# A decoder layer in one launch: order of the last head's output products, the first loads, the shared weights' loads and the first routed product

### Which function is being tuned?

```python
def attn(x):                      # 16 heads of 128, causal
    q, k, v = split(layernorm(x) @ w_qkv)
    sim = tanh(q @ k.T / sqrt(128) / 50) * 50
    o = softmax(causal(sim)) @ v
    return (o * sigmoid(layernorm(x) @ w_gates)) @ w_out

x = x + attn(x)
# token-number experts: 4 experts, chosen by the token's id; Wg = Wu = Wd = ctx_2048
h = layernorm(x)
x = x + where(expert_of(ids) == e, (silu(h @ ctx[e].T) * (h @ ctx[e].T)) @ ctx[e].T)
# 8 routed experts (top 2, inner width 352) and a shared one (704)
h = layernorm(x)
x = x + (silu(h @ sg.T) * (h @ su.T)) @ sd.T + sum_top2(w_e * ((silu(h @ g_e.T) * (h @ u_e.T)) @ d_e.T))
```

### What does the change do?

1. `TAIL_BANKS`, `last_y`, `x_step` and TensorE's tail: the last head's fourth output product comes behind the first token-number down product (and goes to bank 1 in place of bank 7); VectorE's `sum_keys` of the last head moves behind the first activation product, and the `y_add`s are dealt out anew.
2. V's first quarter is loaded third, ahead of x's tiles 2 and 3; GpSimd's subtraction for it waits for the first two normalized tiles.
3. The shared weights' twelve loads are each cut into two halves (24 loads).
4. The first routed up product comes one chunk earlier in the shared expert's last down product.

```diff
@@ -314,7 +314,7 @@
             return XT if g == ETILES - 1 else YB
 
         TURNED_FROM = 4
-        TAIL_BANKS = ((0, 1, 2, 3), (1, 2, 3, 7))
+        TAIL_BANKS = ((0, 1, 2, 3), (1, 2, 3, 1))
         X_FIRST, LAST_AT = 7, 3
 
         def third_bank(u):
@@ -337,7 +337,7 @@
 
             return min(TB + max(u - 1, 0), U)
 
-        SH_PIECES = 2 * KC + 4
+        SH_PIECES = 2 * (2 * KC + 4)
         E_ROWS, E_AHEAD = 4, 6
         LAST_PARTS = ((0, SEQ), (SEQ, SEQ), (2 * SEQ, 2 * P))
         PRE_SLOTS = [u for u in range(HEADS + 2, U) if u % TB != 1][:PRE_JOBS]
@@ -451,10 +451,19 @@
             def load_ct(e):
                 sp.dma_start(plain(store[:, e, :, :, :].rearrange("p l k n -> p l (k n)")), pre_parts[:, :, e * KC * D:(e + 1) * KC * D]).then_inc(S["ct_loaded"], 16)
 
-            for i in range(TB):
+            def load_x(i):
                 sp.dma_start(resid[:, i, :], xv[:, i, :]).then_inc(S[f"x_tile{i}"], 16)
-            for k in range(KC):
+
+            def load_first_v(k):
                 sp.dma_start(wv_raw[:, k, :], wv_in[0][:, k, :]).then_inc(S[f"wv_first{k}"], 16)
+
+            load_x(0)
+            load_x(1)
+            load_first_v(0)
+            load_x(2)
+            load_x(3)
+            for k in range(1, KC):
+                load_first_v(k)
             sp.dma_start(wqk_raw[:, :, :, :], wqk_in[0]).then_inc(S["wqk_loaded"], 16)
             sp.dma_start(wg_raw[:, :, :], wgates).then_inc(S["wg_loaded"], 16)
             sp.dma_start(ids[:, :], token_ids).then_inc(S["ids_loaded"], 16)
@@ -672,6 +681,7 @@
                 low(pre_raw[:, :], pre_split[:, 0, :], pre_split[:, 1, :], "pre_hi", j + 1, "pre_lo")
 
             rsqrt(0, *FIRST_GROUPS[0])
+            pool.wait_ge(S["xn_ready"], 2)
             low_v(0, 0)
             rsqrt(1, *FIRST_GROUPS[1])
             low_v(0, 1)
@@ -750,7 +760,9 @@
             for n, (to, part, first) in enumerate(pieces):
                 pool.wait_ge(S["x_xT_ready"], n + 7)
                 flat = plain(to.rearrange("p k n -> p (k n)"))
-                nc.gpsimd.dma_start(flat, pre_parts[:, part, first:first + flat.shape[1]]).then_inc(S["sh_loaded"], 16)
+                half = flat.shape[1] // 2
+                for at in (0, half):
+                    nc.gpsimd.dma_start(flat[:, at:at + half], pre_parts[:, part, first + at:first + at + half]).then_inc(S["sh_loaded"], 16)
 
             def gather_x(t):
                 if t >= 2:
@@ -1517,17 +1529,15 @@
             o_low(U - 1)
             for i in range(TB):
                 y_add(U - 2, i, TAIL_BANKS[0][i])
-            sum_keys(U - 1)
-
-            def fourth_y():
-                y_factors(U - 1)
-                dve.wait_ge(S["y_ready"], TB * U)
-                y_add(U - 1, TB - 1, TAIL_BANKS[1][TB - 1])
-
-            step("x", 0, first=True, between=fourth_y)
-            for i in range(TB - 1):
-                y_add(U - 1, i, TAIL_BANKS[1][i])
-            step("x", 1)
+
+            def last_y():
+                for i in range(1, TB):
+                    y_add(U - 1, i, TAIL_BANKS[1][i])
+
+            step("x", 0, first=True, between=lambda: sum_keys(U - 1))
+            y_factors(U - 1)
+            y_add(U - 1, 0, TAIL_BANKS[1][0])
+            step("x", 1, between=last_y)
             turn_rows_x(1, 1)
             ln_stats_x(0, TB // 2)
 
@@ -1971,9 +1981,10 @@
                 up("x", g, [matrix(g)], False)
                 if rows_next:
                     transpose_rows_x(rows_next)
+                down("x", g - 1, *matrix(g - 1), second, (lambda: transpose_act_last("x")) if last else None)
                 if not second:
                     pe.wait_ge(S["y_added"], TB * (U - 1) + 1)
-                down("x", g - 1, *matrix(g - 1), second, (lambda: transpose_act_last("x")) if last else None)
+                    output(U - 1, TB - 1, TAIL_BANKS[1][TB - 1])
                 if not last:
                     transpose_act("x", g)
 
@@ -1984,11 +1995,8 @@
             pe.wait_ge(S["y_added"], TB * (U - 2))
             up("x", 0, [matrix(0)], True, to=X_FIRST)
             transpose_rows_x(1)
-            for i in range(TB):
-                if i < TB - 1:
-                    pe.wait_ge(S["y_added"], TB * (U - 2) + TAIL_BANKS[1][i] + 1)
-                if i == TB - 1:
-                    pe.wait_ge(S["x_act"], 1)
+            for i in range(TB - 1):
+                pe.wait_ge(S["y_added"], TB * (U - 2) + TAIL_BANKS[1][i] + 1)
                 output(U - 1, i, TAIL_BANKS[1][i])
             transpose_act("x", 0)
             x_step(0, 1, second=False, rows_next=2)
@@ -2106,7 +2114,7 @@
                 if t == TILES - 3:
                     between[4] = slot_table
                 if t == TILES - 1:
-                    between = {2: first_rows_e, SC - 1: first_up_e}
+                    between = {2: first_rows_e, SC - 2: first_up_e}
                 down_s(t, between)
             e_step(0, 0, first=True)
             pe.wait_ge(S["s_y_out"], TILES)
```

### What did one profiled run look like?

One profiled execution on the slowest core, in us unless ns is written; L12 is line 12 of the kernel. 1 busy time (PEld: TensorE's weight loads), 2 busy tenths in 40 slices (PEclk: granted clock), 3 DMA queues, 4 the chain that ended last, 5 costly groups with the idle time before them and its releaser, 6 DMA issues.

```text
span 1584.3 us, 23799 instructions
## 1 busy us (share of the span) xinstructions
PE 1556.4 (98%) x7776; PEld 1332.5 (84%) x7777; DVE 1040.2 (66%) x2230; ACT 583.0 (37%) x997; POOL 447.3 (28%) x378
## 2 busy tenths in 40 slices
PE   7999999999999999999999999999999999999996
PEld 6888888888888888888888887888888889999995
DVE  4898887788877788887787778655663572222221
ACT  4454443444444334344334334333111323233232
POOL 4445332234223234222233221103200003333342
PEclk9999999999999999999999999999999999999998
DMA  8786664677876786875686776466631036778743
GB/s 297 281 306 230 229 213 150 235 279 275 303 269 228 258 304 251 302 293 220 243 313 249 295 298 257 140 202 206 231 100 47 7 123 210 234 195 270 208 86 40
DMA packets 105812, 351.70 MB, mean 222 GB/s; under 512 B 11056, under 2 KB 31536, under 8 KB 100208
## 3 DMA queue, kind: packets, MB, share of 16 engines
q1 hardware_dynamic: 92688, 312.63, 54.7%
q0 software_dynamic: 13024, 37.79, 10.2%
HBM read 227.18 MB, written 123.19 MB: 221 GB/s over the span
## 4 chain that ended last, share of the span: by engine, by line
PE 93%; DVE 4%; DMA 1%; POOL 1%; issue 1%; ACT 1%; POOLq 0%; SPq 0%; ACTq 0%; DVEq 0%
PE bank L366 30%; PE bank L368 30%; PE bank L367 29%; PE bank L1946 1%; PE bank L2067 1%; POOL store L660 0%; DMA rows<-x_rows,ids_e 0%; DMA wv_raw<-wv_in 0%; PE bank L2024 0%; DMA out<-x_early,ids_e 0%; DVE place_hot L1628 0%; DVE tile_vals L1638 0%; DVE resid L1272 0%; DVE resid L1464 0%; PE bank L1746 0%
## 5 line engine op out<-in xcount | busy, mean ns | idle before, releaser
L701 POOL TENSOR_TENSOR probs<-probs,causal 128x256 f32<-128x256 f32 x126 | 90.2, 737 | 409.9 <-ACT probs L879 409.9
L368 PE MATMUL bank<-store,wqk 128*128 128x512 f32 x512 | 202.1, 395 | 0.0
L367 PE MATMUL bank<-store,wqk 128*128 128x512 f32 x512 | 201.8, 394 | 0.0
L366 PE MATMUL bank<-store,wqk 128*128 128x512 f32 x512 | 201.7, 394 | 0.0
L1272 DVE SCALAR_TENSOR_TENSOR resid<-bank,factor,resid 128x512 f32<-128x512 f32 x256 | 189.2, 741 | 1.3 <-PE bank L368 1.1
L660 POOL TENSOR_TENSOR pre_split<-pre_raw,pre_split 128x1528 fp32r<-128x1528 f32 x34 | 120.3, 3539 | 141.5 <-ACT pre_split L841 141.5
L877 ACT ACTIVATE probs<-bank 128x512 f32<-128x512 f32 x189 | 85.9, 529 | 131.3 <-PE bank L368 131.3
L368 PEld LDWEIGHTS bank<-store,wqk 128*128 128x128 f32 x512 | 96.0, 188 | 22.8
L367 PEld LDWEIGHTS bank<-store,wqk 128*128 128x128 f32 x512 | 96.1, 188 | 20.8
L366 PEld LDWEIGHTS bank<-store,wqk 128*128 128x128 f32 x512 | 96.0, 188 | 19.8
L1303 DVE TRANSPOSE_TENSOR_REDUCE bank<-probs 128x16 f32<-128x512 f32 (+3 forms) x256 | 108.4, 491 | 0.0
(11 more groups left out here) (333 smaller groups left out, 3920.3 us busy)
## 6 DMA issues: line engine op xcount, KB each, us to landing
pre_parts<-pre_split SPq DMA_DIRECT2D x34, 1528.0 KB, 6.5
wqk<-wqk_parts SPq DMA_DIRECT2D x96, 512.0 KB, 3.6
pre_raw<-pre SPq DMA_DIRECT2D x34, 764.0 KB, 7.8
store<-wv_parts SPq DMA_DIRECT2D x12, 2048.0 KB, 9.0
wo<-wo_parts SPq DMA_DIRECT2D x48, 512.0 KB, 6.8
expert_w<-pre_parts SPq DMA_DIRECT2D x8, 2816.0 KB, 11.7
wqk_parts<-wqk SPq DMA_DIRECT2D x16, 1024.0 KB, 5.1
expert_w<-pre_parts SPq DMA_DIRECT2D x8, 1536.0 KB
```

The costliest lines, as they stand in the source:

```text
L366: nc.tensor.matmul(out_ap, a_hi, b_hi, start=first, stop=False)
L367: nc.tensor.matmul(out_ap, a_hi, b_lo, start=False, stop=False)
L368: return nc.tensor.matmul(out_ap, a_lo, b_hi, start=False, stop=last)
L701: nc.gpsimd.tensor_tensor(diagonal, diagonal, causal[:, :, :], ALU.mult).then_inc(S["masked"], 1)
```

### How fast was the old version?

| | |
|---|---|
| time, median of 3 (lowest, highest) | 1588.45 us (1587.54, 1589.22) |
| profiled execution: its own time, its span | 1586.04 us, 1584.3 us |
| TensorE busy (matmul) | 1556.4 us, 98% |
| VectorE / ScalarE / GpSimd busy | 1040.2 / 583.0 / 447.3 us |
| granted TensorE clock, mean | 0.997 |
| chain that ended last, TensorE's share | 93% |

### What happened to the run time?

The kernel needs nearly the same time, 0.15% less.

Over 22 runs each, the kernel before took 1587.77 us (median) and the changed one 1585.12 us: 2.65 us less, ratio 0.9985 with a 95% interval of 0.9979 to 0.9991, or 1.4 to 3.3 us. The profiled execution of the changed kernel took 1585.03 us, with a span of 1583.3 us.

What follows compares the result with a forecast made beforehand. TensorE was taken to bound the kernel. Gains of 1.3 us (tail), 0.4 (load order), 0.4 (routed product) and nothing (halved loads) summed to 2.1 us, 1588.45 to 1586.3, range 1584.4 to 1588.0.

Steps and rivals of the forecast that it cites:

- The tail: End of attention: TensorE's 1.16 us wait before the fourth output product goes, no new wait; 1.3 us saved, with the pipeline fill.
- The load order: Start: V's first quarter lands 1 to 2 us sooner, x's tiles 2 and 3 later; gain 0.4, from -0.3 to 1 us.
- 0.3 us to spare: Start: margin by which the statistics of x's tile 2 stand ahead of the first normalization on VectorE.
- slow case: Start: late x tiles cost 0.7 us, which with delayed gathers gives about 1589.4 us; chance of slower 0.04.
- The routed up product: Hand-over to the routed experts: the displaced triple fills TensorE's waits of 0.24 and 0.38 us; 0.4 us saved.
- The halved shared loads: Shared weights' loads: cutting them in halves touches no wait of TensorE, so nothing gained.
- the premise: Whole kernel: TensorE bounds it, idle stretches sum to a few microseconds, only opening or closing such a gap moves the end.
- the way to the slower side: End of token-number stage: twelve more DMA issues on GpSimd push gathers some 2 us; with late x about 1589.4; chance 0.04.

### Why the prediction came out within its range, and where a step missed

The prediction was 1586.3 us, a gain of 2.1 from a kernel before of 1588.45 us (three runs). Measured was 1585.12, a gain of 2.65 us (1.4 to 3.3) from 1587.77 (22 runs), so 0.7 us of the distance between 1586.3 and 1585.12 is the number it started from. The main cause of the gain is the tail of attention: TensorE's wait of 1.16 us ahead of the fourth output product is gone, and the stretch around it is 1.24 us shorter. Two of the prediction's four terms missed, in opposite directions, so that the sum came out nearer than its terms did. That was luck.

**The tail, 1.3 us forecast: right.** The argument was that TensorE idles 1.16 us because VectorE runs the last head's key sums ahead of the first activation product, and that VectorE would have the first addition ready in time for the moved output product. Cut out of the traces, the stretch from the token-number stage's first to its last transposes took 119.60 to 119.64 us in four executions without the new tail and 118.32 to 118.44 in four with it: 1.24 us, the largest and the cleanest of the four terms. The addition was done 1.3 us before the product started.

**The load order, a gain of 0.4 us forecast: wrong in sign.** The prediction said that V's first quarter would land 1 to 2 us sooner, that x's tile 2 would be pushed back with 0.3 us to spare, and netted the two to a gain. The quarter did land 2 us sooner (rounded at 6.0 and 6.8 us, against 7.8 to 9.1 in five executions with the old order). But tile 2's statistics moved from 5.5 to 6.3 us to 7.4 and 7.5 us, and they stand ahead of the first normalization in VectorE's order, so everything behind, the first V product too, waited for them: the first scores came at 35.46 us (two executions) against 34.93 (five), a loss of 0.5 us. With the statistics moved behind the two normalizations, one line moved, the first V product went from 11.3 to 10.1 us. The kernel then took 1584.18 us, 0.9 us under the changed one, which the timed runs alone cannot tell from no difference. So the step that failed is the size of the delay. The prediction named the danger, but let the term lose at most 0.3 us (0.7 us in its slow case). Tile 2 came 1.1 to 2.0 us later. The 0.3 us to spare were not the rule either: of the five executions with the old order two had them, and in the other three VectorE already waited 0.35 to 0.71 us for tile 2.

**The routed up product, 0.4 us forecast: right.** In four executions without it, the stretch from the first routed rows' transposes to the next-to-last copy took 265.11 to 265.64 us (mean 265.29), in four with it 264.66 to 265.08 (mean 264.85): 0.44 us. The groups do not overlap, but each spreads as widely as they lie apart. The waits say the same: two of 0.24 and 0.38 us went, one of 0.18 us came. The second of the two that went was 0.38 to 0.72 us in the four executions that have it.

**The halved shared loads, nothing forecast: wrong, by a term outside the stages.** The prediction started from the premise that only a gap in TensorE's work moves the end, and said that these loads touch none. That is so: the token-number and the shared stretches are the same with and without them, and the gathers behind them on GpSimd started no later (1089.57 us against 1089.64), so the way to the slower side that the prediction named did not come about either. But TensorE's last product in the kernel before ends at 1570.8 us, 13.5 us before the end of the span, and the premise leaves this part out. (The gaps are also more than the few microseconds that it named: the waits of TensorE there sum to 14.3 us, 7.2 of them ahead of the first transposes.) In the four executions with halved loads, the span ends 7.34 to 7.41 us after the last scatter on GpSimd, in the four without 7.95 to 8.03: 0.6 us less. The halves alone, on the kernel before, show it (and took 1586.48 us beside 1587.64, ratio 0.9994, interval 0.9985 to 1.0003); the earlier routed product alone does not. What became shorter lies behind the last packet that the DMA engines moved: from there to the end of the span it is 4.5 to 4.9 us with the halved loads and 5.1 to 5.4 without. Why twelve more loads shorten that part was not settled: no row of the trace lies in it. The Trainium skill, "Runtime: NRT & Kernel Launch", section "The ~15µs preamble/postamble breakdown", lists a barrier, a reset of semaphores and a reset of the DMA rings behind a kernel; no run here shows which of them became shorter, if any.

By the traces the four terms are -1.24, +0.53, -0.44 and -0.61 us, together -1.8 us. This lies inside the interval of the timed runs; the remainder to their 2.65 us was not traced to a stretch. The timed runs of single parts do not rank them: the tail alone was 0.8 us faster than the kernel before, the halved loads 1.2, the routed product 1.25, and the load order 0.1 slower, each with an interval of 1.4 us to either side.

The attention stretch varied from 943.1 to 944.7 us among the eight executions, and this spread is larger than any term. It does not go with the parts: the four executions taken together on one chip have 944.3 to 944.7 us, the two on another 943.1 and 943.3, and the first pair 943.5 and 943.8. In the four long ones TensorE waits 0.3 to 0.5 us for a load of Q and K's weights, in the others not at all, and a wait without a releaser in the trace is 0.6 to 0.9 us against 0.2 to 0.5. Together that is 0.8 of the 1.0 us between the four long stretches and the four short ones. That the chip makes it is not shown. The start shows the limit of a single pair of traces: the first pair had spans only 1.0 us apart, since the profiled execution of the kernel before had the quickest start of five.

### What carries over to other kernels?

An earlier place in a load queue is paid for by what it overtakes: look at which instruction stands first behind the overtaken tile in its engine's order, and move that instruction back as well. A reduction that only a later step needs belongs behind the operation that TensorE is waiting for. Effects of half a microsecond in 1,600 are read from stretches between common landmarks in several traces, not from one pair of spans, nor from timed runs of which the intervals reach 1.4 us to either side.

### What did the runs show of the hardware?

- How fast the first loads land varies between executions with the same order of loads: V's first quarter, fifth in the queue, was ready for ScalarE at 7.8, 8.8, 8.8, 8.8 and 9.1 us. Tile 2 of x, third in it, was used at 5.5 to 6.3 us, and fourth in it at 7.4 to 7.6.
- While GpSimd subtracts, VectorE's normalization is slower: two normalizations took 1.00 us together at the start, with GpSimd idle, and 2.93 to 2.95 us beside two of GpSimd's subtractions, in all eight executions. By the Trainium skill, "GPSIMD Engine Reference", section "Specifications", GpSimd shares its SBUF interfaces with VectorE, and the two get in each other's way when VectorE's instruction has two SBUF inputs or runs in a 2-port performance mode. The trace agrees with the sharing, with these two numbers; which mode the normalization ran in, no run here shows.
- The part of the span behind the last scatter is not the same for every program: 7.34 to 7.41 us with twelve more loads from GpSimd's queue, 7.95 to 8.03 without. Within a group it keeps to the end of the scatter's instruction (to 0.08 us) more closely than to the last DMA packet (to 0.2 and 0.4 us).
- Halving a load does not halve its time from issue to landing: the two kinds of 708 KB loads took 5.1 and 4.6 us (medians), their halves 4.0 and 4.2 us in the changed kernel. Each further issue held GpSimd's queue for about 0.55 us (1.09 us for two against 0.56 us for one).
